# A narrower text slot, paired bias products and a new order of rounds in the expert stage

## What was changed

Every step of slot 0 now works on `width(0)` = 384 columns (three pairs of token blocks) instead of 512; the other slots keep 512. The router's second and third matmuls of slot 0 (`rh`, `lg`) keep their sizes. For odd slots the shares are transposed onto partitions 32 to 43, by way of 32 further columns ahead of the transposed block, and the bias products of two slots, one on partitions 0 to 11 and one on 32 to 43, are issued one after the other when the even slot is in its third unit; the even slot's accumulation is opened by its first third-layer product instead. The three tables hold new orders.

```diff
+TXT_PAIRS = (TXT_CHUNKS + 1) // 2
...
-        rout = sb("rout", [P, GROUP, NE])
-        routT = xref[0:ROUT, :, :, :, :].rearrange(...)
+        rout_pad = sb("rout_pad", [P, 32 + GROUP * NE])
+        rout = rout_pad[:, 32:].rearrange("p (k x) -> p k x", k=GROUP)
+        def rout_from(k, j, at):
+            end = 32 + k * NE + (j + 1) * ROUT
+            return rout_pad[:, end - ROUT - at:end]
...
+        def width(slot):
+            return TXT_PAIRS * 128 if slot == 0 else COLS
+        def base_of(slot):
+            return 32 * (slot % 2)
...
-                    last = pe.matmul(dst[:, :], nw[:, 0, :], q_of(s), start=True, stop=True)
+                    last = pe.matmul(dst[:, 0:width(s)], nw[:, 0, :], q_of(s), start=True, stop=True)
...
-                        last = pe.transpose(dst[0:ROUT, j * 128:(j + 1) * 128],
-                                            rout[:, s - BATCH[b][0], j * ROUT:(j + 1) * ROUT], ident)
+                        last = pe.transpose(dst[0:at + ROUT, j * 128:(j + 1) * 128],
+                                            rout_from(s - BATCH[b][0], j, at), ident)
...
-            def eb3(s):
-                after(pe, y_done, s - 1)
+            def eb3(s, first):
+                at = base_of(s)
+                if first:
+                    after(pe, y_done, s - 1)
                 pe.wait_ge(cread("r3"), s + 1)
-                pe.matmul(y_bank[s % 2][:, :], par("eb3", ROUT), routT[:, s % GROUP, :], start=True, stop=False,
+                pe.matmul(y_bank[s % 2][:, 0:width(s)], par("eb3")[at:at + ROUT, :], routT(s), start=first, stop=False,
...
-                if t >= 4 and (t - 4) % EPAIRS == 0:
-                    eb3((t - 4) // EPAIRS)
+                if t >= 4 and (t - 4) % (2 * EPAIRS) == EPAIRS - 1 and (t - 4) // EPAIRS < SLOTS - 1:
+                    eb3((t - 4) // EPAIRS, False)
+                    eb3((t - 4) // EPAIRS + 1, True)
+                if t == LAST + 4:
+                    eb3(SLOTS - 1, True)
```

Of the new order, the parts of the tables that place the transposes of the shares and their copies:

```diff
-  PE:  1: r3 0 ... 4: r3 1 ... 6: r3 2 ... 10: r3 3 ... 11: r3 4 ... 16: r3 5 ... 19: r3 6 ... 20: r3 7, r3 8
+  PE:  1: r3 0 ... 5: r3 1, r3 2 ... 10: r3 3, r3 4 ... 16: r3 5 ... 18: r3 6 ... 20: r3 7 ... 22: r3 8
-  ACT: 2: rt 0 ... 5: rt 1 ... 7: rt 2 ... 10: rt 3, rt 4 ... 16: rt 5 ... 19: rt 6 ... 21: rt 7 ... 22: rt 8
+  ACT: 1: rt 0 ... 6: rt 1, rt 2 ... 11: rt 3, rt 4 ... 16: rt 5 ... 19: rt 6 ... 21: rt 7 ... 24: rt 8
```

More of the change, by code:

```diff
@@ L230, in build @@
         LAST, y_last = UNITS - EPAIRS, e1_bank[:, 0:COLS]
[L232 to L248, removed]
@@ L267, in build @@
-        DVE_ROUNDS = {-1: ([("s1", 0), ("k1", 0), ("s1", 1), ("k1", 1), ("s1", 2), ("k1", 2), ("h1", 0), ("s2", 0), ("h2", 0), ("s1", 3), ("h1", 1), ("s2", 1), ("s1", 4), ("h1", 2), ("h2", 1), ("s2", 2), ("ev", 0), ("k1", 3), ("h2", 2), ("h1", 3), ("ns", 0), ("s1", 5), ("k1", 4), ("u2", 0), ("s2", 3)], [], []),
[18 rows of a table removed]
+        PE_ROUNDS = {-1: ([("z1", 0), ("z1", 1), ("z1", 2), ("z1", 3), ("z2", 0), ("z2", 1), ("z1", 4), ("ce", 0), ("z2", 2), ("va", 0), ("z1", 5), ("ce", 1), ("z2", 3), ("ce", 2), ("va", 1), ("z1", 6), ("rb", 0), ("va", 2), ("rh", 0), ("lg", 0), ("ce", 3), ("z2", 4), ("va", 3), ("rb", 1), ("z2", 5), ("rh", 1), ("rb", 2), ("z1", 7), ("lg", 1), ("ce", 4), ("z1", 8), ("va", 4), ("ce", 5), ("rh", 2)], [], []),
+                     1: ([("va", 5)], [("r3", 0)], []),
+                     2: ([("z2", 6), ("lg", 2)], [], []),
+                     3: ([("rb", 3), ("rb", 4), ("rh", 3)], [], []),
+                     4: ([("z2", 7), ("rh", 4)], [("rb", 5), ("ce", 6)], []),
+                     5: ([], [("lg", 3)], [("r3", 1), ("va", 6), ("lg", 4), ("rh", 5), ("r3", 2), ("lg", 5)]),
+                     6: ([], [("z2", 8)], []),
+                     7: ([("ce", 7)], [("va", 7)], []),
+                     8: ([], [("ce", 8)], []),
+                     10: ([("va", 8)], [("r3", 3), ("r3", 4)], []),
+                     12: ([("rb", 6), ("rb", 7)], [("rb", 8)], [("rh", 6)]),
+                     13: ([], [("lg", 6)], []),
+                     14: ([("rh", 7), ("rh", 8)], [], [("lg", 7), ("lg", 8)]),
+                     16: ([("r3", 5)], [], []),
+                     18: ([], [], [("r3", 6)]),
+                     20: ([("r3", 7)], [], []),
+                     22: ([], [], [("r3", 8)])}
@@ new lines, in build @@
+        ACT_ROUNDS = {-1: ([("g1", 0), ("g1", 1), ("g1", 2), ("g2", 0), ("g1", 3), ("g2", 1), ("sq", 0), ("g2", 2), ("g1", 4), ("uc", 0), ("g1", 5), ("sq", 1), ("uc", 1), ("sq", 2), ("uc", 2), ("g2", 3), ("rc", 0), ("g1", 6), ("sq", 3), ("g2", 4), ("uc", 3), ("ex", 0), ("g2", 5), ("rc", 1), ("g1", 7), ("sq", 4), ("g1", 8)], [], []),
+                      0: ([("uc", 4), ("sq", 5), ("rc", 2)], [("uc", 5), ("ga", 0)], []),
+                      1: ([], [], [("rt", 0), ("g2", 6)]),
+                      2: ([], [("rc", 3)], []),
+                      3: ([], [], [("ex", 1), ("g2", 7), ("rc", 4)]),
+                      4: ([], [], [("sq", 6), ("ga", 1), ("uc", 6)]),
+                      6: ([("rt", 1), ("rc", 5), ("rt", 2), ("ex", 2)], [], [("g2", 8), ("sq", 7)]),
+                      7: ([], [], [("uc", 7)]),
+                      8: ([], [], [("sq", 8), ("ga", 2), ("uc", 8)]),
+                      11: ([("rt", 3), ("rt", 4)], [], []),
+                      12: ([], [], [("rc", 6)]),
+                      13: ([], [], [("rc", 7)]),
+                      14: ([("rc", 8)], [], []),
+                      15: ([("ex", 3)], [], []),
+                      16: ([("rt", 5)], [], []),
+                      17: ([], [("ga", 3)], []),
+                      19: ([("rt", 6)], [], []),
+                      21: ([], [], [("rt", 7)]),
+                      24: ([], [("rt", 8)], [])}
@@ new lines, in build @@
+        DVE_ROUNDS = {-1: ([("s1", 0), ("h1", 0), ("k1", 0), ("s1", 1), ("k1", 1), ("s1", 2), ("h1", 1), ("s2", 0), ("h2", 0), ("k1", 2), ("s1", 3), ("s2", 1), ("k1", 3), ("ev", 0), ("h2", 1), ("h1", 2), ("s2", 2), ("h2", 2), ("s1", 4), ("ns", 0), ("ev", 1), ("h1", 3), ("u2", 0), ("k1", 4), ("ev", 2)], [], []),
+                      1: ([("s2", 3), ("h2", 3), ("ns", 1), ("s1", 5), ("k1", 5), ("la", 0), ("u2", 1)], [("sh", 0), ("h1", 4), ("s2", 4), ("ev", 3), ("h2", 4), ("h1", 5), ("s2", 5), ("la", 1), ("u2", 2), ("h2", 5), ("s1", 6), ("ev", 4)], []),
+                      2: ([], [], [("be", 0), ("se", 0), ("k1", 6), ("we", 0), ("ev", 5), ("ns", 2), ("la", 2), ("s1", 7), ("u2", 3), ("h1", 6), ("sh", 1), ("u2", 4)]),
+                      3: ([("k1", 7)], [("s2", 6), ("h2", 6)], []),
+                      4: ([], [("be", 1), ("se", 1), ("u2", 5), ("we", 1), ("la", 3), ("h1", 7), ("s1", 8), ("ev", 6), ("la", 4), ("s2", 7)], []),
+                      5: ([("la", 5)], [("sh", 2), ("h1", 8), ("h2", 7), ("k1", 8)], []),
+                      7: ([], [("s2", 8), ("h2", 8), ("be", 2)], []),
+                      8: ([], [("ev", 7)], [("se", 2)]),
+                      9: ([], [("we", 2)], []),
+                      10: ([("ev", 8)], [("ns", 3)], []),
+                      11: ([("u2", 6)], [], []),
+                      12: ([], [("u2", 7)], []),
+                      13: ([], [], [("u2", 8), ("la", 6)]),
+                      15: ([("la", 7), ("la", 8), ("sh", 3)], [("be", 3)], []),
+                      16: ([], [], [("se", 3)]),
+                      18: ([("we", 3)], [], [])}
@@ L311, in build, with pairs_in, routT @@
         SI = [T[n] for n in ("u", "k0", "uT", "d1", "k1t", "dz2t")]
+        def width(slot):
+            return TXT_PAIRS * 128 if slot == 0 else COLS
+        def pairs_in(slot):
+            return TXT_PAIRS if slot == 0 else PAIRS
         def h_of(slot):
-            return h_all[:, slot, :]
+            return h_all[:, slot, 0:width(slot)]
         def q_of(slot):
-            return q_all[:, slot, :]
+            return q_all[:, slot, 0:width(slot)]
+        def base_of(slot):
+            return 32 * (slot % 2)
+        def routT(slot):
+            at = base_of(slot)
+            flat = xref[at:at + ROUT, :, :, :, :].rearrange("p j k n c -> p (j k n c)")
+            return flat[:, (slot % GROUP) * COLS:(slot % GROUP) * COLS + width(slot)]
         def after(eng, event, n):
@@ L327, in store @@
                 sp.wait_ge(y_done, s + 1)
-                sp.dma_start(out[s], h_of(s)).then_inc(stored, 16)
+                sp.dma_start(out[s, :, 0:width(s)], h_of(s)).then_inc(stored, 16)
             for t in range(UNITS):
@@ L337, in phase3_sync @@
                     rows = slice(b * EXPERTS + 2 * p, b * EXPERTS + 2 * p + 2)
-                    sp.dma_start(shares[b * C:(b + 1) * C, t % SHARES, :, :],
-                                 rout_out[s, rows, :].unsqueeze(0).broadcast_to([C, 2, COLS])
+                    sp.dma_start(shares[b * C:(b + 1) * C, t % SHARES, :, 0:width(s)],
+                                 rout_out[s, rows, 0:width(s)].unsqueeze(0).broadcast_to([C, 2, width(s)])
```

(64 more changed lines are left out.)

53 lines of the change are left out of this document (19 added, 34 removed), and 18 rows, old and new, of the table DVE_ROUNDS.

## What the kernel has to compute

```python
def reference(...):
    h = deformable_attention(x)                       # 8 images, bilinear samples
    h = jnp.concatenate([h, text_embedding(...)], axis=1)
    h = h + memory(layernorm(h))                      # a gradient step on a small MLP, then the MLP
    h = h + moe(layernorm(h))
    return h

def moe(features):                                    # 6 experts, top 2
    rh = relu(features @ router_w1 + router_b1)
    probs = softmax(rh @ router_w2 + router_b2)
    top_w, top_i = top_k(probs, 2)
    weights = softmax(top_w)
    h1 = relu(einsum('bsd,edh->bseh', features, expert_w1) + expert_b1)
    h2 = relu(einsum('bseh,ehf->bsef', h1, expert_w2) + expert_b2)
    out = einsum('bsef,efo->bseo', h2, expert_w3) + expert_b3
    return sum(take(out, top_i) * weights)
```

## Baseline

| what | value |
|---|---|
| median of three runs | 879.82 us (879.6 to 883.92) |
| the profiled execution's own time | 885.02 us |
| span of that execution in the trace | 883.2 us |
| PE busy over the span | 667.4 us (76%) |
| DVE busy over the span | 693.6 us (79%) |
| ACT busy over the span | 321.8 us (36%) |
| POOL busy over the span | 498.0 us (56%) |
| last gather on POOL ends | about 656 us |
| first expert unit on PE | 753.80 us |

### Profiler output for the unedited kernel

One profiled execution on the slowest core, in us unless ns is written; L12 is line 12 of the kernel. 1 busy time (PEld: TensorE's weight loads), 2 busy tenths in 40 slices (PEclk: granted clock), 3 DMA queues, 4 the chain that ended last, 5 costly groups with the idle time before them and its releaser, 6 DMA issues.

```text
span 883.2 us, 12782 instructions
## 1 busy us (share of the span) xinstructions
PE 667.4 (76%) x3889; PEld 471.0 (53%) x3889; DVE 693.6 (79%) x1709; ACT 321.8 (36%) x828; POOL 498.0 (56%) x526
## 2 busy tenths in 40 slices
PE   5477776676677668867866766677678988999997
PEld 4366575455555656754655556466547654333322
DVE  6697987797888879778978888797789668886644
ACT  1143224134322422342243224223323355765664
POOL 4777777777777777777777777777771000000000
PEclk9587979899899888879999998899899998999999
DMA  7343343334333433433343334333331000363656
GB/s 221 89 156 102 108 150 105 106 102 154 103 105 108 148 106 102 154 103 105 105 150 107 101 110 145 101 107 103 104 105 32 0 1 0 73 150 90 164 133 154
DMA packets 32479, 96.39 MB, mean 109 GB/s; under 512 B 9788, under 2 KB 9868, under 8 KB 31176
## 3 DMA queue, kind: packets, MB, share of 16 engines
q0 software_dynamic: 24896, 67.35, 25.5%
q1 hardware_dynamic: 7344, 28.54, 11.3%
q10 hardware_dynamic: 216, 0.22, 0.1%
HBM read 93.49 MB, written 2.58 MB: 109 GB/s over the span
## 4 chain that ended last, share of the span: by engine, by line
POOL 51%; PE 19%; issue 18%; DVE 8%; ACT 1%; DMA 1%; POOLq 1%; SPq 0%; ACTq 0%; DVEq 0%
POOL gath L725 51%; PE b_kv L415 3%; PE b_v L427 3%; PE b_aux L449 2%; PE b_w L449 1%; DVE gathw L1414 1%; PE b_smp L864 1%; PE b_aux L382 1%; DMA xref<-x_ref 1%; PE b_aux L434 1%; PE b_aux L797 1%; PE b_smp L427 1%; DVE ho L1311 1%; PE b_aux L403 1%; DVE xrefw L1175 0%
## 5 line engine op out<-in xcount | busy, mean ns | idle before, releaser
L725 POOL DMA_INDIRECT gath<-x_pairs,row x512 | 488.2, 953 | 163.3 <-issue 155.4
L1414 DVE TENSOR_TENSOR gathw<-gath,b_w 128x512 f32<-128x512 f32 x256 | 158.7, 682 | 99.0 <-DMA gath<-x_pairs,row 98.5
L913 PE MATMUL b_smp<-w_early,gathw 128*128 128x128 f32 x1024 | 165.6, 315 | 83.5 <-DVE gathw L1414 83.5
L913 PEld LDWEIGHTS b_smp<-w_early,gathw 128*128 128x128 f32 x1024 | 132.0, 160 | 129.4 <-DVE gathw L1414 121.9
L924 PE MATMUL b_kv<-w_late,smpT 128*128 128x128 f32 x512 | 117.4, 316 | 102.4 <-DVE h_all L1317 101.7
L924 PEld LDWEIGHTS b_kv<-w_late,smpT 128*128 128x128 f32 x512 | 90.0, 220 | 119.7 <-issue 103.6
L967 ACT ACTIVATE smpT<-b_smp 128x512 f32<-128x512 f32 x64 | 38.2, 598 | 182.8 <-PE b_smp L913 182.5
L1311 DVE TENSOR_REDUCE ho<-av 128x64 f32<-128x512 f32 x66 | 64.1, 971 | 0.0
L925 PE MATMUL b_v<-w_late,smpT 128*128 128x128 f32 x256 | 60.5, 326 | 0.0
L1101 ACT ACTIVATE prob<-score 128x64 f32<-128x64 f32 x64 | 16.4, 257 | 108.3 <-DVE score L1322 108.3
L925 PE MATMUL b_kv<-w_late,smpT 128*128 128x128 f32 x256 | 52.9, 291 | 0.0
(11 more groups left out here) (362 smaller groups left out, 1225.5 us busy)
## 6 DMA issues: line engine op xcount, KB each, us to landing
gathw<-rout_out SPq DMA_DIRECT2D x54, 256.0 KB, 5.1
xref<-x_ref SPq DMA_DIRECT2D x9, 1024.0 KB, 5.7
gath<-x_pairs,row POOLq DMA_INDIRECT x512, 2.7
tokens_out<-h_all SPq DMA_DIRECT2D x9, 256.0 KB, 2.0
w_late<-late SPq DMA_DIRECT2D x1, 2089.5 KB, 12.0
w_early<-early SPq DMA_DIRECT2D x1, 424.0 KB, 3.4
rout_out<-xref ACTq DMA_DIRECT2D x9, 24.0 KB
txt_cat<-txt_table,txt_row POOLq DMA_INDIRECT x5, 6.1
```

What stands on the lines that cost most here:

```text
L725: pool.indirect_dma_start(dst, None, table, bass.IndirectOffsetOnAxis(ap=index.bitcast(U32), axis=0), engine_sem=index_used).then_inc(done ...
L913: last = pe.matmul(b_smp[:, j * 128:(j + 1) * 128], gathw[:, c % 2, k, j * 128:(j + 1) * 128], ident, is_transpose=True, start=(k == 0), s ...
L1414: dve.tensor_tensor(gathw[:, c % 2, :, j * 128:(j + 1) * 128].rearrange("p k (n c) -> p n k c", n=2), gath[:, c % RING, two, :].rearrange( ...
```

## Measured

New time over old: 0.9899, so faster.

The changed kernel took 873.07 us (median of nine runs, 871.94 to 878.95) where before took 883.92 us (nine runs, 878.74 to 887.88) in the same comparison: a ratio of 0.9899, 95% interval 0.9872 to 0.9926. A second comparison gave 0.9894 (0.9872 to 0.9917). The kernel is about 1% faster, some 9 us.

A forecast was written before the change was run, and what follows sets the result against it. TensorE was taken as the limit of the last stage, with VectorE nearly as full at 740 to 760 us. Savings of 4.2, 2.4 and 1.1 make 7.7 us, less about 0.9: 873.0 us, range 867.5 to 878.0.

The forecast's parts named there:

- The prediction's term: Last stage, TensorE: eight of nine bias products go out as four pairs, each costing about one product; 4.2 us saved.
- its narrower units: Last stage, TensorE: the text slot's three units, some 3.2 us each, lose a quarter of their columns; 2.4 us saved.
- the lead's term: Before the first expert unit: about seven text-slot VectorE operations of some 0.65 us shrink by a quarter; about 1.1 us saved.
- places where the new order meets waits: Last stage: allowance for waits met by the new order of rounds; about 0.9 us taken off the gain.
- The prediction's way to a slower kernel: Last slot's shares copied two rounds later: two 6.12 us VectorE waits reach TensorE, costing 12.2 us; slower by over 0.5%: 0.07.
- The stages ahead: The first 680 us, paced by the gathers, should not move.
- The tail: The closing part of the last stage belongs to an image slot, so it should stay as it was.

## Looking back

### Why the prediction was right

Four terms are used below. The last stage is divided on TensorE at the first product with the updated weights and at the first layers of the expert units 0, 3 (the first image slot's) and 26 (the last): the lead, units 0 to 2, units 3 to 25, and the tail. A low-clock stretch is one of some 3.4 us in which the granted clock was 0.50, 1.2 and not 2.4 GHz.

**The main cause.** TensorE fills the rounds of the last stage, and the change takes work from it there: the bias products of two slots run on two row tiles in the time of one. With the pairs alone the kernel was 0.41% faster (interval 0.10 to 0.72%), 3.6 us, and units 3 to 25 took 98.93 us at full clock, where before took 103.79, or an estimated 102.1 without its one low-clock stretch, of which half is taken as lost. On top of that come the narrower text slot and the new order, which pay together. The measured ratios to before:

| parts | old order | new order |
|---|---|---|
| none | 1 | 1.0036 |
| pairs | 0.9959 | 0.9947 |
| narrow slot | 0.9969 | not run |
| both | 0.9977 and 0.9948 | 0.9899 and 0.9894 |

Each measured one has an interval of 0.17 to 0.31% to either side. With the pairs in place, neither the narrow slot nor the new order alone makes a difference clear of noise; both together take another 0.6%. That the clock made the difference is unlikely: where before, the whole change, and the pairs with the narrow slot in the old order ran side by side, the mean granted clock of all their runs was 0.895, 0.897 and 0.896 over the whole program, and 0.002 of 880 us is 1.8 us.

**The pairs.** The prediction's term was four products of 1.05 us, 4.2 us. Its mechanism holds: in the trace a pair takes 1.06 us. The Trainium skill, "TensorE: Matmul & The Clock Gate", section "Measured speedup vs the span model", gives a pack of tiles about the duration of one matmul plus 4 ns for each further tile; the trace agrees, as the pair's pieces start within 0.01 us of each other. In the old order the term was somewhat too large, 3.6 us by the time and some 3.2 by the traces, because not every product cost its round 1.05 us: in the late rounds of before a single product lengthened a round by only 0.66 us (4.15 against 3.49 us from first layer to first layer), as a pair does after the change (4.16 against 3.48 us).

**The text slot.** The prediction gave its narrower units 2.4 us and its lead 1.1 us, 3.5 together. Alone the narrow slot gave 0.31% (0.09 to 0.53%), 2.7 us. In the old order the lead's term is what the traces show: 36.29 us before and 35.15 with the narrow slot and the pairs, each with two low-clock stretches, 1.1 us; units 0 to 2 went from 12.34 to 10.74 us, 1.6 us and not 2.4. In the new order, with the pairs, the slot is worth more: units 0 to 2 went from 13.54 to 11.41 us, 2.1 us, and the lead from 35.87 to 32.90 us, each with one low-clock stretch, 3.0 us. Of these 3.0 us, TensorE's busy time accounts for 1.0 (30.81 to 29.82 us) and its idle time for 2.0. VectorE's busy time in the lead fell by 1.2 us (29.43 to 28.25), close to the 1.1 us that the prediction counted. So the count of the work was right, and what it missed is that in the new order engines also wait less for each other when the slot is narrow. Which of these waits decides was not located, and each number comes from one trace of a kernel.

**The order of rounds.** The prediction took off 0.9 us for places where the new order meets waits, and this step had the wrong sign for the whole kernel. Alone the new order cost 0.36% (0.10 to 0.62%), 3.2 us; but in company it pays. The narrow slot with the pairs took 879.51 us in the old order and 874.51 in the new one, on one chip, with intervals of the ratios that do not meet. It is fitted to the other two parts: with each slot's bias product by itself its units 3 to 25 took about 104.0 us, with the pairs 98.04, less than the 98.93 of the pairs in the old order; and its units 0 to 2, 13.54 us with the wide slot, come to 11.41 with the narrow one. The cost that the prediction foresaw is there, 0.7 us in units 0 to 2 (10.74 against 11.41 us), but the gains are larger: 1.3 us in the lead (34.22 against 32.90 us, each with one stretch) and 1.3 to 1.9 us in units 3 to 25 (98.93 and 99.56 against 97.62 us). So of the 5 us between the medians the traces place some 2.0 to 2.6. The rest was not located; stretches of low clock and the stage ahead, which neither order touches, differ between executions.

**The other side.** The prediction's way to a slower kernel was that the last slot's shares, copied out two rounds later, hold up the last units. It is seen, but small. VectorE in the first trace of the change:

```profile
864.89 1.29 DVE L718 TENSOR_TENSOR gath<-gath,gathw 128x512 f32<-128x512 f32 x2 [2.94 <-DMA gathw<-rout_out]
...
869.62 1.29 DVE L718 TENSOR_TENSOR gath<-gath,gathw 128x512 f32<-128x512 f32 x2 [0.86 <-DMA gathw<-rout_out]
```

It waited 2.94 us for the load and 0.86 us for the last one, and the tail, from unit 26 to the end, became 14.3 us, 1.0 us longer than the 13.3 of before. In a second execution of the same kernel the tail was 13.3 us, and with the copy put back two rounds earlier it was 13.3 us too and the kernel no faster to measure (0.9885 against 0.9899 and 0.9894, each with an interval of about 0.5% in width). One difference between the two executions is the way of these shares through memory: from the start of their store to VectorE's product 7.27 us passed in the first (857.62 to 864.89) and 6.65 us in the second (852.73 to 859.38). Two waits of 6 us passed on to TensorE, as the prediction priced this way, did not come.

**What stayed.** The stages ahead were forecast not to move: the last stage began at 717.44 us before and at 717.19 after, and the last gather ended at 667.6 us (not at about 656, as the table ahead has it) and at 665.9. That the two lie so close is partly chance, as in the other traces the stage began between 714.98 and 722.62 us. The tail stayed as forecast in all traces but the one above.

**The sum.** 7.7 us less 0.9 us made 6.8 us from a before of 879.82 us, hence 873.0; measured were 873.07 us. That the two agree to 0.1 us is chance. The three runs of before that the forecast started from lay low (its median was 883.92 us over nine runs in the comparison), and the ratio of 0.9899 is a gain of 8.9 us, 2 us more than the sum. The interval of that gain, 6.5 to 11.3 us, holds the 6.8 us, so the size was forecast within what can be measured. Taken from traces without a low-clock stretch in the part, the lead went from 34.13 us (that of the kernel with the pairs alone, whose lead is unchanged) to 32.41, units 0 to 2 from 12.34 to 11.40 and units 3 to 25 from an estimated 102.1 to 97.62, 7.1 us together. But the terms stand in other places than the prediction put them: the pairs and the units of the text slot alone were worth less than their terms, and the order and the narrow slot together more.

### What to carry to other kernels

A small product that stands alone between full ones can hold the array as long as a full one (here 1.05 us with 12 rows); two on different row tiles, issued back to back into different banks, took as long as one (1.06 us). An order of work that was fitted to a kernel is part of it: tested without the work it was fitted to, it can look like a loss, so parts of a joint change have to be timed together as well as alone. Where executions differ by more than the effect, divide the stage by landmarks and set aside the low-clock stretches before comparing traces.

### What the runs showed of the hardware

The granted clock fell to the lower level (0.50, 1.2 GHz) in stretches of 3.4 to 30.7 us ahead of the tail, and not only when TensorE was idle: the fall of before at 803 us came after 20 us in which it was busy 20.00 of 20 us (780 to 800), and it was busy 2.00 of 2 us in the window in which the clock fell (802 to 804). The number of such stretches in the stage differed from execution to execution: none with the pairs alone, 6.8 us in one trace of the whole change and 3.4 in another, and 34 us with the narrow slot alone, where one stretch lasted 30.7 us. With one or two traces of each kernel, whether the changes have a part in it is not shown. The Trainium skill, "TensorE: Matmul & The Clock Gate", section "What's actually happening", has the lower clock as the default state that activity releases; the falls at 731 and 741 us of before come with TensorE busy 1.26 of 2 us (730 to 732) and 1.48 of 2 us (740 to 742), but the one at 803 does not fit.
